# The last turn of three loops as a pass of its own, without work for a next batch or expert, in a decoder layer on one core

### Which function is being tuned?

```python
# x: (16, 256, 512), ctx: (16, 256, 512), 16 heads
x = x + self_attention(layernorm(x))        # latent keys (128 wide) shared by all heads, causal
x = x + cross_attention(layernorm(x), ctx)  # latent keys and values, RoPE, window of 8 keys by segment id
x = x + mixture(layernorm(x))               # one shared expert, 7 routed experts, top 2

def mixture(flat_x):                        # 4096 tokens, 585 slots per expert
    out = shared_ffn(flat_x)
    for e in range(7):
        rows = select(e)                    # the tokens of this expert
        out[rows] += weight[rows] * ffn_e(flat_x[rows])   # x1 * silu(x2) @ w2
    return out
```

### What was edited?

The bodies of the loops of self-attention and cross-attention over the batches, and of the routed experts over the experts, become functions with a flag `more`. On each engine the loop runs one turn less with `more=True`, and a loop of one turn with `more=False` follows it, in which the layer norm, the keys, the first heads and the masks of a next batch, and the rows and weights of a next expert, are left out. In cross-attention SyncE, which loads two batches ahead, leaves its loads out in the last two turns; the loads of experts run one turn less. The diffs of the other engines follow the same pattern.

```diff
@@ self_attention, SyncE
-            def batch_of(i, ahead=None):
+            def batch_of(i, ahead=None, more=True):
                 val = Values(sp, i)
                 now = Batch(val, 0)
                 nxt = sp.snap((i + 1) % B)
                 xt_read, out_done, out_stored = now.done(2, 2), now.done(1, 1 + SEED), now.done(16, 16)
-                hold(sp, xt_mm, xt_read, sp_step)
-                sp.dma_start(xin[:], x[bass.ds(nxt, 1)].rearrange("o (t p) c -> p (o t) c", p=P)).then_inc(x_in, 16)
+                if more:
+                    hold(sp, xt_mm, xt_read, sp_step)
+                    sp.dma_start(xin[:], x[bass.ds(nxt, 1)].rearrange("o (t p) c -> p (o t) c", p=P)).then_inc(x_in, 16)
...
-            with sp.Fori(AHEAD_AT + 1, B) as i:
+            with sp.Fori(AHEAD_AT + 1, B - 1) as i:
                 batch_of(i)
+            with sp.Fori(B - 1, B) as i:
+                batch_of(i, more=False)
...
@@ self_attention, TensorE
-            with pe.Fori(0, B) as i:
+            def heads(i, more):
                 val = Values(pe, i)
...
                 pe.wait_ge(q_lo, unit.done(H - 1))
-                transposed_norm(nxt)
+                if more:
+                    transposed_norm(nxt)
                 scores(unit, H - 1)
                 probs_t(unit, H - 2)
                 projected(pair, H - 4, both)
-                latent(nxt)
-                query(unit, H, 0)
+                if more:
+                    latent(nxt)
+                    query(unit, H, 0)
                 probs_t(unit, H - 1)
                 projected(pair, H - 3, both)
                 mixed(pair, unit, H // 2 - 1)
-                pe.wait_ge(k_lo, nxt.done(1, 1))
-                scores(unit, H)
-                query(unit, H + 1, 1)
+                if more:
+                    pe.wait_ge(k_lo, nxt.done(1, 1))
+                    scores(unit, H)
+                    query(unit, H + 1, 1)
                 projected(pair, H - 2, both[:1])
-                latent_rows(nxt)
-                scores(unit, H + 1)
+                if more:
+                    latent_rows(nxt)
+                    scores(unit, H + 1)
                 projected(pair, H - 2, both[1:])
                 projected(pair, H - 1, both[:1])
-                query(unit, H + 2, 2)
-                probs_t(unit, H)
-                query(unit, H + 3, 3)
-                probs_t(unit, H + 1)
-                scores(unit, H + 2)
+                if more:
+                    query(unit, H + 2, 2)
+                    probs_t(unit, H)
+                    query(unit, H + 3, 3)
+                    probs_t(unit, H + 1)
+                    scores(unit, H + 2)
                 projected(pair, H - 1, both[1:])
+
+            with pe.Fori(0, B - 1) as i:
+                heads(i, True)
+            with pe.Fori(B - 1, B) as i:
+                heads(i, False)
...
@@ cross_attention, SyncE
-                with sp.Fori(0, B) as i:
+                def batch_of(i, more):
...
                     sp.dma_start(res[:], rows_of(x1, bass.ds(i, 1))).then_inc(res_in, 16)
-                    hold(sp, xt_mm, xt_done, sp_step)
-                    sp.dma_start(xin[:], rows_of(x1, bass.ds(after, 1))).then_inc(x_in, 16)
-                    hold(sp, ct_lo, ct_done, sp_step)
-                    sp.dma_start(ctr[:], context_of(bass.ds(after, 1))).then_inc(ctx_in, 16)
+                    if more:
+                        hold(sp, xt_mm, xt_done, sp_step)
+                        sp.dma_start(xin[:], rows_of(x1, bass.ds(after, 1))).then_inc(x_in, 16)
+                        hold(sp, ct_lo, ct_done, sp_step)
+                        sp.dma_start(ctr[:], context_of(bass.ds(after, 1))).then_inc(ctx_in, 16)
                     hold(sp, out_ready, out_done, sp_step)
                     sp.dma_start(rows_of(x2, bass.ds(i, 1)), res[:]).then_inc(stored, 16)
                     hold(sp, stored, out_stored, sp_step)
+
+                with sp.Fori(0, B - 2) as i:
+                    batch_of(i, True)
+                with sp.Fori(B - 2, B) as i:
+                    batch_of(i, False)
 
...
@@ cross_attention, TensorE
                         mixed(pair, unit, j)
-                    norm_t(nxt, 0)
+                    if more:
+                        norm_t(nxt, 0)
                     scores(unit, pair, H - 1)
-                    latent(nxt, pair, HP)
-                    norm_t(nxt, 1)
+                    if more:
+                        latent(nxt, pair, HP)
+                        norm_t(nxt, 1)
                     probs_t(unit, H - 2)
                     projected(pair, H - 4, both[:1])
-                    query_latent(nxt, pair, HP)
-                    rotated_keys(nxt)
+                    if more:
+                        query_latent(nxt, pair, HP)
+                        rotated_keys(nxt)
                     projected(pair, H - 4, both[1:])
                     probs_t(unit, H - 1)
-                    pe.wait_ge(qc_lo, nxt.done(1, 1))
-                    rope(pair, HP)
+                    if more:
+                        pe.wait_ge(qc_lo, nxt.done(1, 1))
+                        rope(pair, HP)
                     projected(pair, H - 3, both)
-                    query(pair, HP, 0)
-                    swapped(pair, HP)
-                    query(pair, HP, 1)
+                    if more:
+                        query(pair, HP, 0)
+                        swapped(pair, HP)
+                        query(pair, HP, 1)
                     mixed(pair, unit, HP - 1)
-                    rope(pair, HP + 1)
-                    pe.wait_ge(kr_lo, nxt.done(1, 1))
-                    scores(unit, pair, H)
+                    if more:
+                        rope(pair, HP + 1)
+                        pe.wait_ge(kr_lo, nxt.done(1, 1))
+                        scores(unit, pair, H)
                     projected(pair, H - 2, both)
-                    swapped(pair, HP + 1)
-                    scores(unit, pair, H + 1)
-                    latent_rows(nxt)
-                    probs_t(unit, H)
-                    query(pair, HP + 1, 0)
-                    query(pair, HP + 1, 1)
+                    if more:
+                        swapped(pair, HP + 1)
+                        scores(unit, pair, H + 1)
+                        latent_rows(nxt)
+                        probs_t(unit, H)
+                        query(pair, HP + 1, 0)
+                        query(pair, HP + 1, 1)
                     projected(pair, H - 1, both)
-                    probs_t(unit, H + 1)
-                    scores(unit, pair, H + 2)
-                    pe.wait_ge(kn_ready, nxt.done(1, 1))
-                    mixed(pair, unit, HP)
+                    if more:
+                        probs_t(unit, H + 1)
+                        scores(unit, pair, H + 2)
+                        pe.wait_ge(kn_ready, nxt.done(1, 1))
+                        mixed(pair, unit, HP)
+
+                with pe.Fori(0, B - 1) as i:
+                    heads(i, True)
+                with pe.Fori(B - 1, B) as i:
+                    heads(i, False)
...
@@ routed_experts, ScalarE
-            with act.Fori(0, E) as i:
+            def expert(i, more):
...
-                split1(nxt, 0, now.done(UNITS, 2))
+                if more:
+                    split1(nxt, 0, now.done(UNITS, 2))
                 gate_of(now, UNITS - 1)
                 act.wait_ge(up_mm, now.done(UNITS, UNITS))
-                rows_t(nxt, 0)
+                if more:
+                    rows_t(nxt, 0)
                 hidden(now, UNITS - 1)
-                rows_t(nxt, 1)
+                if more:
+                    rows_t(nxt, 1)
                 for t in range(2, CT):
                     output(now, t - 2)
-                    rows_t(nxt, t)
+                    if more:
+                        rows_t(nxt, t)
                 output(now, CT - 2)
-                split1(nxt, 1, now.done(UNITS, UNITS))
+                if more:
+                    split1(nxt, 1, now.done(UNITS, UNITS))
                 output(now, CT - 1)
-                split2(nxt, now.done(CT, CT))
+                if more:
+                    split2(nxt, now.done(CT, CT))
+
+            with act.Fori(0, E - 1) as i:
+                expert(i, True)
+            with act.Fori(E - 1, E) as i:
+                expert(i, False)
...
@@ routed_experts, GpSimd
-            with g.Fori(0, E) as i:
+            def expert(i, more):
                 val = Values(g, i)
                 now, nxt = Batch(val, 0), Batch(val, 1)
-                split1(nxt, 0)
+                if more:
+                    split1(nxt, 0)
                 for t in range(CT - 1):
                     add(now, t)
-                split1(nxt, 1)
+                if more:
+                    split1(nxt, 1)
                 add(now, CT - 1)
-                split2(nxt)
+                if more:
+                    split2(nxt)
                 done = now.done(16 * CT, 16 * CT)
```

(160 more changed lines are left out.)

56 lines of the change are left out of this document (30 added, 26 removed).

### Where does the old version spend its time?

How to read it: one execution, slowest core, us unless ns; L and a number is a source line. 1 busy time by engine, 2 the same in 40 slices (tenths; PEclk the granted TensorE clock), 3 DMA queues, 4 the chain that set the end, 5 groups by cost and what they waited for, 6 DMA issues and landing times. The chain is left out here.

```text
span 3159.8 us, 59872 instructions
## 1 busy us (share of the span) xinstructions
PE 2986.2 (95%) x19718; PEld 2654.9 (84%) x19718; DVE 2146.4 (68%) x6566; ACT 1615.6 (51%) x4368; POOL 698.9 (22%) x738
## 2 busy tenths in 40 slices
PE   5999999999999998799999999999999997779898
PEld 4898898989988897688888898888888886368797
DVE  5666666666666666687878778787877786584333
ACT  4444444444444444455555555555555554523354
POOL 1000000000000000333333333333333331006366
PEclk9999999999999999899999999999999998889999
DMA  3000200000000002000000000000000002503376
GB/s 137 21 20 20 73 20 20 20 20 20 25 35 20 20 20 100 24 27 27 27 27 23 17 27 27 27 18 21 27 27 27 27 27 95 192 34 122 116 177 148
DMA packets 87412, 149.67 MB, mean 47 GB/s; under 512 B 10526, under 2 KB 24350, under 8 KB 86864
## 3 DMA queue, kind: packets, MB, share of 16 engines
q1 hardware_dynamic: 77216, 132.31, 12.0%
q0 software_dynamic: 10160, 16.93, 2.5%
HBM read 97.81 MB, written 60.70 MB: 50 GB/s over the span
## 5 line engine op out<-in xcount | busy, mean ns | idle before, releaser
L1000 ACT ACTIVATE raw<-raw,b_top 128x256 f32<-128x256 f32 x518 | 259.4, 502 | 248.0 <-DVE b_top L1140 248.0
L555 POOL TENSOR_TENSOR a_res<-a_res,a_bp 128x512 f32<-128x512 f32 x32 | 41.0, 1282 | 1111.5 <-DVE a_pr L460 1111.5
L1283 POOL TENSOR_TENSOR b_qp_lo<-raw,b_qp_hi 128x256 fp32r<-128x256 f32 x130 | 95.2, 733 | 799.5 <-ACT raw L982 799.5
L1006 ACT ACTIVATE b_pt_hi<-b_t_ps 128x512 fp32r<-128x512 f32 x258 | 154.3, 598 | 208.1 <-PE b_t_ps L1403 208.1
L351 ACT ACTIVATE a_pr<-a_pr,a_top 128x128 f32<-128x128 f32 x259 | 104.1, 402 | 282.4 <-DVE a_top L450 282.4
L1140 DVE CUSTOM_DVE_ANT_0 raw<-b_s_ps,b_mask 128x256 f32<-128x256 f32 x518 | 198.4, 421 | 71.3 <-PE b_s_ps L1393 67.1
L104 PE MATMUL b_o_ps<-b_wvo_hi,b_z_hi 128*128 128x512 f32 x512 | 210.4, 411 | 1.6
L104 PE MATMUL a_o_ps<-a_wp_hi,a_y_hi 128*128 128x512 f32 x512 | 204.2, 399 | 0.0
L106 PE MATMUL a_o_ps<-a_wp_hi,a_y_lo 128*128 128x512 f32 x512 | 202.5, 396 | 0.0
L105 PE MATMUL a_o_ps<-a_wp_lo,a_y_hi 128*128 128x512 f32 x512 | 202.3, 395 | 0.0
L106 PE MATMUL b_o_ps<-b_wvo_hi,b_z_lo 128*128 128x512 f32 x512 | 201.9, 394 | 0.0
(11 more groups left out here) (373 smaller groups left out, 11088.8 us busy)
## 6 DMA issues: line engine op xcount, KB each, us to landing
e_xin<-xg SPq DMA_DIRECT2D x8, 1300.0 KB, 9.7
b_xin<-x SPq DMA_DIRECT2D x18, 512.0 KB, 4.0
b_ctr<-in_ctx_t SPq DMA_DIRECT2D x18, 512.0 KB, 4.7
xg<-s_zeros SPq DMA_DIRECT2D x7, 1300.0 KB, 16.3
a_xin<-in_x SPq DMA_DIRECT2D x17, 512.0 KB, 3.2
a_res<-in_x SPq DMA_DIRECT2D x16, 512.0 KB, 4.0
x<-a_res SPq DMA_DIRECT2D x16, 512.0 KB, 2.7
raw<-x SPq DMA_DIRECT2D x16, 512.0 KB, 3.6
```

The source lines that it names most:

```text
L1000: last = act.activation(pr[n][:, t, :], pr[n][:, t, :], ACT.Exp, bias=top[n][:, t:t + 1], scale=-1.0, accum_out=rsum[n][:, t:t + 1])
L1006: act.activation(pt[0][:, :, h % 2, :], t_ps[:].rearrange("p (k t) -> p k t", k=ST), ACT.Copy).then_inc(pt_hi, 1)
L1283: g.tensor_tensor(qp[1][:], qplain[:], qp[0][:].bitcast(F32), ALU.subtract).then_inc(qp_lo, 1)
```

### What were the times without the change?

| what | value |
|---|---|
| time, median of 3 runs (lowest to highest) | 3158.69 us (3157.57 to 3160.04) |
| the profiled execution's own time / its span | 3161.6 us / 3159.8 us |
| mean granted TensorE clock, share of full speed | 0.976 |
| busy: TensorE, VectorE, ScalarE, GpSimd | 95%, 68%, 51%, 22% |
| mean of one L1140 (mask, cross), x518, two for each head | 421 ns |
| mean of one L1000 (exponential, cross), x518, two for each head | 502 ns |
| mean of one L1151 (normalize, cross) | 705 ns |
| mean of one L1006 / L1155 (hi and lo part of the transposed weights, cross) | 598 / 687 ns |
| mean of one L104 with output a_o_ps / b_o_ps (projection, overlapping its neighbours) | 399 / 411 ns |

### What was expected?

TensorE was taken to bound the two attention loops (95% busy), their last turns shortening to a bare chain. Savings of 8.6, 13.3 and 3.5 us sum to 25.4; less about 2 us, this gives 3135 us, range 3129 to 3143.

### What happened to the run time?

Change in run time: -0.6%.

The changed kernel takes 3139.47 us as the median of 4 runs (3137.65 to 3142.78), the kernel before 3159.09 us beside it: a ratio of 0.994, with a 95% interval from 0.9922 to 0.9957. That is 19.6 us less. The profiled execution took 3137.65 us with a span of 3135.8 us.

The account below looks back on a forecast made before the run.

Parts of the forecast that it names:

- every term of the sum: Savings forecast for the three last turns: self-attention 8.6 us, cross-attention 13.3, experts 3.5, together 25.4 us.
- about 2 us were taken off as a lump: Deduction from the 25.4 us for hand-overs in the bare chains and for entering three new loops.
- the serial chain of its last head: Attention loops' ends: masking, exponentials, normalizing, transposing, hi and lo copies, mixing, copying, last projections, residual addition, store, without filler.
- 8.6 us forecast: End of self-attention: the store comes at about 1226 us instead of 1234.6.
- the last mask: Self-attention's last turn: it can start behind the copy at 1214.5 us, at about 1215.2.
- the length of the links: Self-attention's last chain: links of 0.4 to 0.7 us, the mixing, twelve projection matmuls at about 0.23 us pitch.
- 13.3 us forecast: End of cross-attention: the store comes at about 2645.5 us instead of 2658.8.
- the chain itself: Cross-attention from 2631.6 us: copy 1.3, masking to normalizing 3.2, transposing and splitting 1.9, mixing 1.5, copies 1.4, projections 2.9, addition 1.3.
- 3.5 us forecast: End of the experts: last scatter-add starts about 3 us sooner; ScalarE's missing splits may give half a microsecond more.
- the price of the weight split: Experts' end, GpSimd: a split of 2.9 us between two additions goes, so the last starts about 3 us sooner.
- to take the issue for the end: Experts' end: the chain ends in the scatter-adds, and the last addition's sooner start was counted as saving, 3.5 us.
- The feared stall on new code: Entries into three last passes: engines stall 10 us each, giving about 3163 us; slower by over 0.2% had chance 0.03.

### Why the prediction held, with terms that were too large

The forecast was 3135 us (3129 to 3143), and 3139.5 us was measured. The direction and the mechanism held. Read from the traces, every term of the sum was too large: 25.4 us were added up and 21.8 are there. That the forecast lies so near owes something to luck: about 2 us were taken off as a lump, with no row behind its size, and made up for more than half of that.

**What makes the kernel faster.** The forecast said that a last turn without the next batch's work shortens to the serial chain of its last head, and not by the TensorE work removed. That is the main cause of the 19.6 us, and runs bear out both halves of it. With the separate pass alone, all work kept, the kernel took 3160.2 us beside 3160.1: the split itself gains nothing, and the gain is the work left out. With 21 matmuls put back on TensorE, into its waits in the shortened last turn of cross-attention, the turn stayed at 72.32 us: what it now waits for is VectorE, and ScalarE ahead of it. Nor does the gain equal the TensorE time left out: with cross-attention alone changed TensorE was busy 17.7 us less, and its last turn became 11.7 us shorter.

**Self-attention: 8.6 us forecast, 7.8 in the trace** (73.45 to 65.61 us), and 8.7 in the time of the kernel with this stage alone changed. The start of the chain was placed right: the forecast let the last mask start 0.7 us behind the start of the copy of the mixed result's low part, and it starts 0.6 us behind it. The failed step is the length of the links behind it: from that copy to the store 12.2 us pass, where the forecast had 11.5. Of these 0.7 us, 0.4 lies between the start of the last projections and the start of the residual addition, for which 2.8 us were allowed and 3.2 pass; for the others the forecast gives only a range, 0.4 to 0.7 us a link. Entering the pass has no part in it: from the preceding store to that copy 53.4 us pass in both kernels.

**Cross-attention: 13.3 us forecast, 11.9 in the trace** (84.18 to 72.32 us), and 12.7 in the time with this stage alone. The failed step is the chain itself: it was laid as if it held only the last head. The engines run in program order, and the head before still had work in the queue. Its exponentials and normalizing delayed the hi and lo copies of the mixed result, and with them the last mask, by about 0.8 us, and the copies of its transposed weights, placed behind the last head's exponentials and normalizing, held the last transposes for 0.66 us (ready at 2627.87, started at 2628.53). That makes the 1.4 us. The other links sum to the forecast's 12.6 us, but not each by itself: masking to normalizing takes 2.8 us instead of 3.2, and the projections 3.2 instead of 2.9.

**Experts: 3.5 us forecast, 2.1 measured.** Two steps failed. The first is the price of the weight split that held up the last scatter-add: the forecast took its whole length, about 3 us, and added 0.5 us for the sooner start of the first addition. The first addition did come 0.5 us sooner. But without the split the additions still follow each other at 1.86 us, so the last one came 2.2 us nearer to the one before it (1.87 us instead of 4.10) and was issued 2.9 us sooner in all, not 3.5. The second is to take the issue for the end. Without the pause the DMA engines are still full with the earlier additions, at a share of 1.0 for some 8 us, and the last traffic comes 4.6 to 4.9 us behind the last issue in the four traces without the split, against 4.0 to 4.3 in the four with it. That takes most of the other 0.8 us; up to 0.3 us passes between the last traffic and the end of the span, for a reason that was not found.

**Entering new passes: about 2 us were taken off,** together with hand-overs. The separate passes were measured alone, with all work kept: the last turns of the two attention stages took 0.4 and 0.3 us longer than the turns in the middle, and the kernel 0.1 us, within its interval of 0.1%. In self-attention most of that does not lie at the entry but between the residual addition and its store. The feared stall on new code, 10 us for each pass, does not exist here, although 0.17 MB more of instructions are fetched.

**The rest.** The shortened turns make 21.8 us in the traces; the medians show 19.6 and, timed again, 20.4. Kernels with the stages changed one by one gain 8.7, 12.7 and 2.1 us, 23.4 together. All of these agree within the intervals. The kernel before varies by 10 us from run to run, and the setup of cross-attention alone by 5.5 us between traces, so the last 2 or 3 us stay open.

### What carries over to other kernels?

A software-pipelined loop does its prefetch work once too often. In this kernel, leaving it out of the last turn was worth the difference between the old turn and the bare chain of the last unit of work: 7.8 us of 73 and 11.9 us of 84. Follow that chain through every engine in program order, with the leftovers of the unit before. In the bare tail of cross-attention work in TensorE's waits was free; what could shorten it further is the order on VectorE and ScalarE, which no run here tried. Price an instruction that is removed by the distance between its neighbours with and without it (4.10 and 1.87 us here), not by its own length. At the end of a kernel, count to the landing of the last DMA and not to its issue.

### What did the runs show of the hardware?

- A last turn as a separate loop pass, with code run for the first time and all work kept, took 0.3 to 0.4 us longer than the turns in the middle.
- Scatter-adds of rows of 2 KB, issued by GpSimd every 1.86 us, filled the DMA engines (share 0.99 to 1.02) at only 122 to 134 GB/s; in the kernel before, 10 us into the last expert's turn, the same engines moved up to 410 GB/s while they loaded rows and weights.
- The traffic of a scatter-add issued 1.86 us behind another ended 4.6 to 4.9 us behind its issue (four traces); issued 4.1 us behind the other, 4.0 to 4.3 us (four traces).
- TensorE's granted clock stayed at its upper level (1.00 in the profile's rows) through the shortened tail of cross-attention, in spite of waits of 1.4 to 1.7 us.
- A stretch of the same code, the setup of cross-attention with its first batch, took between 158.4 and 163.9 us in different traces, more than the whole gain of the experts' stage.
